# An expert layer whose tiles are gathered by a list of tokens and added to the residual in memory, with the second expert weights loaded during the attention

## What was changed

- In the attention, each window's sums are inverted and its contexts divided on GpSimd, by DMAs through memory on the queue of SyncE, one window behind. The next unit's q and k loads are issued in three parts. The q and k stacks of even units lie in the space of W2's experts 0 to 3; W2 is loaded in the attention, half at its start, half in its last unit. The 9 MB clearing of slots is gone.
- Routing loads divided contexts only, without padding rows, and picks the top two inside the steps. It stores the normalised rows in token order. Each slot's token, target row and weight come from products of one-hot matrices on TensorE, in eight pieces, with the one-hots formed on VectorE. The scatter phase is gone.
- An expert tile fetches its 128 rows by an indirect DMA, and its weighted results are added to the residual in memory by another. Both are issued on GpSimd, the fetch for the tile three later ahead of the addition. An addition is issued when the one before has landed.
- The last phase has no gather; it loads, normalises and stores in eight parts, and the outer residual is loaded during the experts.

```diff
+THIRDS = (((0, LEAD),), ((0, REST), (1, LEAD[:2])), ((1, LEAD[2:]), (1, REST)))
...
+    def store(self, sp, w):
+        sp.wait_ge(self.copied, w + 1)
+        for h in range(4):
+            sp.dma_start(self.inv[32 * h:32 * h + 32, :], self.csb[32 * h + DH:32 * h + DH + 1, :]).then_inc(
+                self.sums_spread, 16)
+        sp.wait_ge(self.inverse, w + 1)
+        sp.dma_start(self.scr["inv"].rearrange("h (p t) -> (h p) t", p=32), self.inv[:]).then_inc(self.inv_stored, 16)
+        sp.wait_ge(self.inv_stored, 16 * w + 16)
+        for h in range(4):
+            sp.dma_start(self.inv_rows[32 * h:32 * h + DH, :], self.scr["inv"][h].partition_broadcast(DH)).then_inc(
+                self.inv_loaded, 16)
+        sp.wait_ge(self.divided, w + 1)
+        for h in range(4):
+            sp.dma_start(self.scr["ctx"][w, DH * h:DH * h + DH, :], self.csb[32 * h:32 * h + DH, :]).then_inc(
+                self.stored, 16)
...
+    def divide(self, pool, w):
+        pool.wait_ge(self.sums_spread, 64 * w + 64)
+        pool.tensor_tensor(self.inv[:], self.inv[:], self.mone[:], ALU.pow).then_inc(self.inverse, 1)
+        pool.wait_ge(self.inv_loaded, 64 * w + 64)
+        pool.tensor_tensor(self.csb[:], self.csb[:], self.inv_rows[:], ALU.mult).then_inc(self.divided, 1)
...
                 def unit(u):
                     nxt = divmod(u + 1, GROUPS) if u + 1 < UNITS else None
-                    if nxt:
-                        if u > 0:
-                            sp.wait_ge(S("pv"), 4 * KT * u)
-                        for odd in range(2):
-                            load_qk(sp, *nxt, (u + 1) % 2, odd, LEAD + REST, "qk_loaded")
                     for qc in range(3):
+                        if 4 * u + qc > 0:
+                            out.store(sp, 4 * u + qc - 1)
+                        if nxt:
+                            for odd, parts in THIRDS[qc]:
+                                load_qk(sp, *nxt, (u + 1) % 2, odd, parts, "qk_loaded")
+                        elif qc == 0:
+                            beside.load_w2(sp, range(4))
                         neg_max(4 * u + qc + 1)
+                    out.store(sp, 4 * u + 2)
...
                 beside.start(sp)
                 neg_max(0)
-                beside.clear_slots(sp)
...
+                def load_ctx(k, groups):
+                    for g in groups:
+                        r = 64 * (g % 2)
+                        sp.dma_start(cx[k % 2][r:r + 64, g // 2, :], cin[k // 4, k % 4, g]).then_inc(
+                            S(f"ctx{k % 2}"), 16)
...
+                def project(k):
+                    pe.wait_ge(S(f"ctx{k % 2}"), 16 * GROUPS * (k // 2 + 1))
+                    wait(pe, S("x_mid"), k - 1)
                     for q in range(NQ):
-                        for g in range(GROUPS):
-                            ins = pe.matmul(tok[b][:, q, :], cx[b][:, g, q * P:(q + 1) * P], wo[:, g, :],
-                                            start=(g == 0), stop=(g == GROUPS - 1))
+                        for d in range(CH):
+                            ins = pe.matmul(tok[k % 2][:, q, :], cx[k % 2][:, d, q * P:(q + 1) * P], wo[:, d, :],
+                                            start=(d == 0), stop=(d == CH - 1))
...
+                for r in range(PIECES):
+                    pe.wait_ge(S("weighted"), r + 1)
+                    for i in range(PIECE):
+                        ins = pe.matmul(slots, at_place[r % DEEP][:, i, :], at_tile[r % DEEP][:, i, :],
+                                        start=(r == 0 and i == 0), stop=(r == PIECES - 1 and i == PIECE - 1))
+                    ins.then_inc(S("slots"), 1)
...
+                def choose(k):
+
+                    at = slice(NQ * k, NQ * k + NQ)
+                    v.wait_ge(S("logits"), k + 1)
+                    v.tensor_copy(lg[:, at, :], psl[k % 2]).then_inc(S("choice"), 1)
+                    v.drain()
+                    for n in range(NQ * k, NQ * k + NQ):
+                        v.max(t8[:, n, :], lg[:, n, :])
+                    v.drain()
+                    for n in range(NQ * k, NQ * k + NQ):
+                        v.max_index(i8[:, n, :], t8[:, n, :], lg[:, n, :])
...
+                for r in range(PIECES):
+                    if r >= DEEP:
+                        v.wait_ge(S("slots"), r - DEEP + 1)
...
+                    these = slice(PIECE * r, PIECE * r + PIECE)
+                    ids = after_id[:, PIECE * r % N:PIECE * r % N + PIECE]
+                    v.tensor_tensor(at_tile[r % DEEP][:, :, 0:NT], along(tile_at[:], NT), across(tiles_of[:, these], NT),
+                                    ALU.is_equal)
+                    v.tensor_tensor(at_place[r % DEEP][:], along(iota[:], P), across(places_of[:, these], P),
+                                    ALU.is_equal)
+                    v.drain()
+                    v.tensor_tensor(at_tile[r % DEEP][:, :, 0:NT], at_tile[r % DEEP][:, :, 0:NT], across(ids, NT),
+                                    ALU.mult).then_inc(S("one_hot"), 1)
...
+                def fetch(j):
+                    wait(pool, S("x_turned"), j)
+                    pool.indirect_dma_start(xs[:], None, scr["xn"], bass.IndirectOffsetOnAxis(
+                        ap=token[:, j:j + 1], axis=0)).then_inc(S("x_slots"), 16)
+
+                def spread(j):
+                    pool.wait_ge(S("y"), j + 1)
+                    pool.indirect_dma_start(scr["x_mid"], bass.IndirectOffsetOnAxis(ap=target[:, j:j + 1], axis=0),
+                                            y[j % 2][:], None, compute_op=ALU.add).then_inc(S("y_added"), 16)
+
+                fetch(0)
                 pool.memset(ident[:], 0.0)
...
+                pool.nop().then_inc(S("y_free"), 2)
+                fetch(1)
+                fetch(2)
+                for j in range(NT):
+                    if j + 3 < NT:
+                        fetch(j + 3)
+                    if j > 0:
+                        pool.wait_ge(S("y_added"), 16 * j)
+                        pool.nop().then_inc(S("y_free"), 1)
+                    spread(j)
+                pool.wait_ge(S("y_added"), 16 * NT)
 
...
-                    wait(v, S("y_stored"), 16 * j)
+                    v.tensor_copy(part[par][:], at(share, j))
                     v.wait_ge(S("down"), j + 1)
-                    v.tensor_tensor(y[:], psD[par][:, 0:C], b2[:, e, :], ALU.add).then_inc(S("y"), 1)
+                    v.tensor_tensor(y0[par][:], psD[par][:, 0:C], b2[:, e, :], ALU.add)
+                    v.drain()
+                    v.wait_ge(S("y_free"), j + 1)
+                    v.tensor_scalar(y[par][:], y0[par][:], part[par][:], None, ALU.mult).then_inc(S("y"), 1)
...
-            for n in range(N):
-                for k in range(2):
-                    pool.indirect_dma_start(scr["x_slots"], bass.IndirectOffsetOnAxis(ap=slot[:, n, k:k + 1], axis=0),
-                                            xn[:, n, :], None).then_inc(scattered, 16)
-            pool.wait_ge(scattered, 16 * 2 * N)
...
-
-                def gather(n):
-                    wait(pool, S("summed"), n - 1)
-                    for j in range(2 * NQ):
-                        pool.indirect_dma_start(ye[n % 2][:, j, :], None, scr["y_slots"], bass.IndirectOffsetOnAxis(
-                            ap=slot[:, NQ * n + j // 2, j % 2:j % 2 + 1], axis=0)).then_inc(
-                            S(f"gathered{n % 2}"), 16)
...
+                def stats(n):
+                    v.wait_ge(S(f"loaded{n}"), 16)
+                    for q in range(NQ * n, NQ * n + NQ):
+                        v.bn_stats(st[:, q, :], xm[:, q, :])
+                    v.drain()
+                    for q in range(NQ * n, NQ * n + NQ):
+                        v.bn_aggr(mv[:, q, :], st[:, q, :])
+                    v.drain()
+                    v.tensor_scalar(rs[:, part(n)], mv[:, part(n), 1], EPS, None, ALU.add).then_inc(S("stats"), 1)
+
+                def residual(n):
+                    if n == 0:
+                        v.wait_ge(pre.x1_loaded, 16)
+                    v.wait_ge(S("norm"), n + 1)
+                    v.tensor_tensor(x1[:, part(n), :], x1[:, part(n), :], xm[:, part(n), :], ALU.add).then_inc(
+                        S("done"), 1)
+
                 for n in range(NS):
-                    k = n % 2
...
-    def clear_slots(self, sp):
-        sp.dma_start(self.scr["x_slots"].rearrange("(p t) d -> p t d", p=P),
-                     self.zero[:].unsqueeze(1).to_broadcast([P, NT, C])).then_inc(self.loaded, 16)
+        self.load_w2(sp, range(4, E_))
+
+    def load_w2(self, sp, experts):
+
+        for e in experts:
+            sp.dma_start(self.w2[:, e], self.w["W2"][e].rearrange("(k p) n -> p k n", p=P)).then_inc(
+                self.w2_loaded, 16)
```

More of the change, by code:

```diff
@@ L832, with __init__, sb, clear @@
 TURN_KT = KT - AHEAD + 1
-def attention_phase(nc, scr, beside):
+class Contexts:
+    def __init__(self, nc, ctx, scr):
+        def sb(name, shape):
```

(230 more changed lines are left out.)

350 lines of the change are left out of this document (134 added, 216 removed).

## The computation

```python
q, k, v = (split_heads(h @ W) for W in (Wq, Wk, Wv))       # h = layernorm(x); 16 heads of 16
attn = softmax(q @ k.T / sqrt(16))
x = x + merge_heads(attn @ v) @ Wo
xt = layernorm(x).reshape(-1, 256)                          # 4096 tokens
wts, idx = top_k(softmax(xt @ Wg), 2)                       # of 8 experts
wts = wts / wts.sum()
ye[e] = gelu(xt @ W1[e] + b1[e]) @ W2[e] + b2[e]            # 256 -> 1024 -> 256
out = x + sum_k wts[k] * ye[idx[k]]                         # then x_outer + LN(out)
```

## Baseline

| What | Value |
|---|---|
| time, median of 3 runs | 2880.56 us (2878.78 to 2882.06) |
| the profiled execution: its own time, its span | 2882.49 us, 2880.8 us |
| TensorE busy | 2427.5 us (84%) |
| VectorE busy | 1890.3 us (66%) |
| ScalarE busy | 1703.4 us (59%) |
| GpSimd busy | 433.1 us (15%) |
| read from and written to memory | 111.61 MB, 73.40 MB |

### One profiled run, no edit

One profiled execution on the slowest core, in us unless ns is written; L12 is line 12 of the kernel. 1 busy time (PEld: TensorE's weight loads), 2 busy tenths in 40 slices (PEclk: granted clock), 3 DMA queues, 4 the chain that ended last, 5 costly groups with the idle time before them and its releaser, 6 DMA issues. The chain is left out here.

```text
span 2880.8 us, 52910 instructions
## 1 busy us (share of the span) xinstructions
PE 2427.5 (84%) x20034; PEld 1267.4 (44%) x20035; DVE 1890.3 (66%) x2468; ACT 1703.4 (59%) x3356; POOL 433.1 (15%) x520
## 2 busy tenths in 40 slices
PE   4699999738999999999999999995740899999930
PEld 2456666412222222222222222222640799999930
DVE  6688886348999999998999999970450222222226
ACT  4477775315888888888888888884110333333310
POOL 2122232130000000000000000000017111111146
PEclk8899999858999999999999999998865899999975
DMA  2022232287040120404031030003735111111136
GB/s 88 8 74 74 66 96 72 66 231 181 6 67 9 34 39 16 60 9 64 9 53 23 16 56 13 20 6 92 207 92 206 35 36 36 36 36 36 35 108 196
DMA packets 151643, 188.04 MB, mean 65 GB/s; under 512 B 14400, under 2 KB 121920, under 8 KB 151328
## 3 DMA queue, kind: packets, MB, share of 16 engines
q1 hardware_dynamic: 138768, 149.40, 20.4%
q0 software_dynamic: 12112, 34.49, 3.5%
q10 hardware_dynamic: 576, 1.57, 0.4%
HBM read 111.61 MB, written 73.40 MB: 64 GB/s over the span
## 5 line engine op out<-in xcount | busy, mean ns | idle before, releaser
L1066 DVE TENSOR_REDUCE part_max<-ps_scores 128x2 f32<-128x1024 f32 x1024 | 1205.5, 1221 | 137.0 <-PE ps_scores L971 109.4
L1050 ACT ACTIVATE probs<-ps_scores_t 128x512 f32<-128x512 f32 x2048 | 1106.5, 596 | 196.5 <-PE ps_scores_t L988 136.1
L988 PE MATMUL ps_scores_t<-q_stack,k_stack 99*32 99x512 bf16 (+1 forms) x8192 | 638.5, 384 | 15.6 <-DMA q_stack<-neg_max_rows 7.6
L1001 PE MATMUL ps_ctx<-probs,v_tiles 128*32 128x512 f32 x4096 | 535.5, 597 | 8.3 <-ACT probs L1050 7.1
L971 PE MATMUL ps_scores<-k_stack,q_stack 64*128 64x512 bf16 x2048 | 379.8, 396 | 53.1 <-DMA q_stack<-scr_parts 32.2
L988 PEld LDWEIGHTS ps_scores_t<-q_stack,k_stack 99*32 99x32 bf16 (+1 forms) x8192 | 189.0, 96 | 474.2 <-ACT probs L1050 288.7
L1582 ACT ACTIVATE xn<-e_xt,expert_vec 128x128 f32<-128x128 f32 x142 | 57.2, 453 | 418.1 <-PE e_xt L1534 418.1
L1544 PEld LDWEIGHTS e_up<-xn 128*128 128x128 f32 x2272 | 266.7, 193 | 6.1 <-DVE xn L1617 1.4
L1544 PE MATMUL e_up<-xn 128*128 128x128 f32 x2272 | 267.2, 277 | 2.0 <-ACT xn L1582 1.0
L971 PEld LDWEIGHTS ps_scores<-k_stack,q_stack 64*128 64x128 bf16 x2048 | 95.4, 93 | 381.3 <-issue 214.8
L1556 PE MATMUL e_down<-expert_w,xn 128*128 x1136 | 256.8, 380 | 0.0
(11 more groups left out here) (201 smaller groups left out, 2150.5 us busy)
## 6 DMA issues: line engine op xcount, KB each, us to landing
expert_w<-in_W SPq DMA_DIRECT2D x16, 1024.0 KB, 14.0
scr_parts<-qk_parts SPq DMA_DIRECT2D x16, 768.0 KB, 6.6
k_stack<-scr_parts SPq DMA_DIRECT2D x90, 128.0 KB, 10.6
q_stack<-scr_parts SPq DMA_DIRECT2D x90, 128.0 KB, 10.8
scr_x_slots<-expert_zero_row SPq DMA_DIRECT2D x1, 9088.0 KB, 27.6
xn<-scr_x_slots SPq DMA_DIRECT2D x71, 128.0 KB, 2.0
scr_y_slots<-xn POOLq DMA_DIRECT2D x71, 128.0 KB, 2.9
scr_v_aug<-v_aug SPq DMA_DIRECT2D x16, 512.0 KB, 3.6
```

The lines of the kernel that those rows point to most:

```text
L988: ins = pe.matmul(psS[c:c + COLS, n % 3, :], kst[all_rows(h), par, h, kt * P + c:kt * P + c + COLS], qst[all_rows(h), par, h, QW * qc:QW * ...
L1001: ins = pe.matmul(psC[32 * h:32 * h + 32, :], vt[:, kt, 32 * h:32 * h + 32], pb[kt % 2][:, h, :], start=(kt == 0), stop=(kt == KT - 1))
L1050: act.activation(pb[kt % 2][:, h, :], psS[:, ring(w, kt, h) % 3, :], ACT.Exp, scale=DH ** -0.5).then_inc(S("ring_read"), 1)
L1066: v.tensor_reduce(pmx[:, 2 * p:2 * p + 2, a, c], psM[:, n % 2], AX.X, ALU.max).then_inc(S("max_read"), 1)
```

## Expected

Where the change acts, three stretches were taken as bound by transfers and their latency, one by TensorE. The sum 2881 - 120 (routing and scatter) - 66 (end) + 12 (attention), near 2710, became 2715 us with fresh waits; range 2670 to 2768.

## Measured

Run time went down by 7.2%.

The changed kernel takes 2673.16 us (2670.74 to 2674.0) against 2879.67 us (2878.21 to 2882.06): a ratio of 0.9284, 95% interval 0.927 to 0.9297. The profiled execution spans 2672.3 us, 208.5 less than before.

What follows compares the result with a forecast made beforehand.

Steps and rivals of the forecast that it cites:

- Between routing and tiles: From slots known to first tile: one-hots (30 us) and a start of 10 replace nearly 100 us; 60 us back.
- At the end: After the last addend: 116 us, with 64.4 us of gathers issued in it, becomes some 50; 66 us back.
- Routing's steps: Routing: a step falls from 13.89 us to an estimated 9.3, with half the products; eight steps give back about 37 us.
- the old rate: Routing's transfers: about 3 MB a step in 13.89 us, some 216 GB/s, also used for the new end's 8 MB.
- round trip of sums: Ahead of routing's steps: dropping the sums' round trip gives back some 15 us.
- choosing inside the steps: Routing: choosing the top two inside the steps gives back about 8 us.
- The tiles held: Expert tiles: stay bound by TensorE at 7.24 us; a fetch and an addition cost GpSimd about 1 us each.
- The danger that the prediction named: Expert tiles: late additions pace them; at 10 us a tile, 196 us more, about 2910 us; slower end given 0.06.
- The step that failed: Attention: the W2 half ahead of the first maxima delays first scores by an estimated 12 us; context divisions should hide.

## Review

### Why the prediction was right, and where it missed

The forecast was 2715 us, with 2670 to 2768 as its range; the kernel took 2673.2, near the low end. The main cause is where the forecast put it: the two stretches that moved rows by index, between routing and the experts' tiles and behind the tiles, gave back 126.6 of the 208.5 us, while a tile, which now fetches and adds its own rows, still takes 7.25 us. But only the first stretch owes that to the moves themselves: left out alone, the scatters were worth 61.2 us and the gathers 16.9.

- Between routing and tiles, 60 us were to come back; it was 54.5. With the scatters alone left out of the old kernel, the stretch fell from 92.8 to 31.6 us: they set its end. The forecast had put it at nearly 100. The lists by one-hots and the start of the tiles take 38.3 us in the new kernel, near the 40 forecast; the one-hots are 27 of them, paced by VectorE. Most of the other 11 are the first fetch: issued just behind the 4 MB load of the outer residual, it landed after 9.3 us, where the median fetch took 2.8. No run moved that load.
- At the end, 66 us were forecast and 72.1 measured, with a wrong reason beside it, so the number was luck. The forecast put 64.4 us of gathers into the old phase and 8 MB at 216 GB/s into the new one. With the gathers alone left out, the old phase fell by 16.9 us only: VectorE's chain set it, 9.33 us a step. By its timeline the new phase is a VectorE loop too, 3.14 us a part, since the weighted sums moved into the tiles and the normalising to ScalarE.
- Routing's steps were to take 9.3 us each, since a step would move 2 MB at the old rate; they took 7.45 in the rows shown, and eight steps gave back 42.4 us, not 37. By the traces the transfers end last in both kernels, but not by much. In the old one a step moved 3.1 MB in 13.89 us (226 GB/s), and VectorE's scaling waited for them 0.2 to 2.2 us a step once the loop was under way; right behind stood 11.5 us of TensorE's products and 2.3 of the scaling itself, so that fewer bytes alone would have saved an estimated 2 us a step at most. In the new one a step moves 2.1 MB in 7.45 us (281 GB/s), TensorE waits 0.7 to 2.5 us for them in most steps, its projection has half the products (3.72 us in place of 8.86) and the scaling is gone. So the fixed rate did not hold, and the step needed the halved products as much as the bytes. Nor are bytes the only candidate: in both kernels SyncE holds a later step's loads until the store of an earlier step's rows has landed, with waits of up to 10.2 us before and 4.5 after. No run tested any of this. Dropping the round trip of sums (15 forecast, 15.7 measured) and choosing inside the steps (8 and 9.2) came out as put.
- The tiles held, but only by the order on GpSimd. The forecast gave a fetch and an addition about 1 us of GpSimd each; the addition took 1.92, and both still fit beside a tile. With each addition issued ahead of the fetch, a tile took over 13 us and the kernel 3090.4 us, slower than before the change, because the fetch then stood behind the tile's result. The danger that the prediction named is another, additions that land so late that they pace the tiles; it did not come: an addition lands 4.1 us after its issue (median), a fetch after 2.8, both inside a tile, and only the very last addition waited for the one before (2.9 us). The plain scatters of the old kernel landed after 2.4 us. The Trainium skill, "DMA: Bandwidth & Descriptors", section "Anatomy of one DMA — SWDGE (gpsimd) path", gives a DMA issued from GpSimd 2.0 us and its bytes at 436 GB/s, an estimated 2.3 us for the 128 KB of a tile's rows. The scatters agree with that; the fetches and additions took more.
- The step that failed is the attention: 12 us were to be lost, because half of W2 is loaded ahead of the first maxima (the largest scores of each row, which the softmax's scores wait for), and 16.2 were won, 28 of the 42 us by which the forecast was high. The load cost nothing: SyncE had issued it by 652.8 us and then waited 4.3 us for the maxima; their DMAs were issued at 657.1 us and the first scores began at 662.7 in both kernels. 8.7 us of what was won come from one wait of TensorE in the old kernel's first unit (four windows), for the four small DMAs of the next maxima. They were issued at 699 us in both kernels, but in the old one 9 MB of zeros and 24 loads were ahead of them in SyncE's queue, and TensorE could go on only at 711.0. The other 7.5 us of the old kernel are slips of 0.3 to 3.5 us at the starts of later units; their cause is not settled. The zeros put back alone into the new kernel cost 0.1 us, the loads issued whole 42.9, by waits for the same small DMAs; both together were not put back, so that the 8.7 us belong to the pair is argued, not shown. So loading in parts matters above all because the contexts' stores now share that queue.
- Loading W2 early had no gain of its own in the sum. Put back behind routing, the load cost 10 us (2683.1 us): under the scatters it had been hidden, and it would have come into the open with them gone.

### What to carry over

A phase that only moves rows is worth what it takes until the next thing in line would end it, so take it away alone and read that stretch before crediting the busy time of its DMAs: 61.6 us of scatters were worth 61 in their stretch, 64.4 us of gathers only 17. When urgent small DMAs share a queue with bulk loads, issue the bulk in parts whose landing fits before the small ones are due. When a loop of gathers and additions runs on one engine in order, put what the next tile waits for ahead of what only the end waits for.

### What the hardware showed besides

- An indirect DMA that adds in memory took 1.92 us of GpSimd's issue against 1.01 for a gather of as many rows, and landed after 4.1 us (median; 3.6 to 8.3) against 2.8. The profile's bar of a DMA issued from GpSimd does not reach to the landing: a scatter with a bar of 0.96 us landed after 2.4. The Trainium skill says so too, in "Perfetto Trace Analysis", section "Summary: the profiler window per engine type": the bar ends when the descriptors are made, and the movement of the data is hidden.
- After the 9 MB of zeros were issued, SyncE's next DMA took 21.3 us to issue, in the old kernel and in the new one with the zeros put back. In the old kernel, where 3 MB of loads followed, the first window ended 8.7 us later than in the new one; with the zeros put back and 1 MB of loads behind them, 0.1 us later.
- With the additions issued ahead of the fetches, TensorE paused about 3 us in each tile; the mean granted clock, which moves between 1.2 and 2.4 GHz, was 0.77 of full there, against 1.00 without the pauses, and the products after a pause took up to 6.3 us in place of 3.62.
